# Softmax attention: the transposed maximum into spare columns of a score bank, the next maximum ahead of the division, weighing one unit behind at the end of each step

**Profiler page.** How to read it: one execution, slowest core, us unless ns; L and a number is a source line. 1 busy time by engine, 2 the same in 40 slices (tenths; PEclk the granted TensorE clock), 3 DMA queues, 4 the chain that set the end, 5 groups by cost and what they waited for, 6 DMA issues and landing times.

```text
span 654.5 us, 14690 instructions
## 1 busy us (share of the span) xinstructions
PE 541.3 (83%) x5758; PEld 446.9 (68%) x5759; DVE 220.9 (34%) x567; ACT 172.0 (26%) x441; POOL 162.2 (25%) x240
## 2 busy tenths in 40 slices
PE   4599898764039999908979999999989899999990
PEld 2466578654039999904657888888635889999990
DVE  2372101685201222153144443333433334343323
ACT  2226560210013333303531111212211123333230
POOL 6213210030762333311032111111045012222221
PEclk9899997955559999957995555555789889999996
DMA  8999513020211222177000000000312001111105
GB/s 233 253 278 222 220 61 136 2 73 0 71 60 43 60 60 60 42 244 309 1 4 2 2 2 3 2 2 3 145 42 77 7 25 49 42 43 43 42 30 171
DMA packets 30529, 51.77 MB, mean 79 GB/s; under 512 B 4300, under 2 KB 25059, under 8 KB 29329
## 3 DMA queue, kind: packets, MB, share of 16 engines
q1 hardware_dynamic: 25873, 41.73, 20.9%
q0 software_dynamic: 4608, 9.35, 4.8%
HBM read 36.87 MB, written 14.21 MB: 78 GB/s over the span
## 4 chain that ended last, share of the span: by engine, by line
PE 74%; DVE 8%; issue 6%; DMA 5%; ACT 3%; POOL 3%; SPq 1%; DVEq 0%; POOLq 0%; ACTq 0%
PE PS L1485 10%; PE PS L1465 7%; PE PS L1470 7%; PE PS L1701 5%; PE PS L1475 4%; DMA arena<-in_wt 4%; PE PS L1585 3%; PE PS L1543 3%; PE PS L1654 3%; PE PS L1276 2%; POOL Xs L465 2%; PE PS L1450 2%; PE PS L1687 2%; PE PS L1301 2%; PE PS L1649 2%
## 5 line engine op out<-in xcount | busy, mean ns | idle before, releaser
L481 POOL DMA_INDIRECT Ys<-arena,dest x50 | 48.9, 979 | 147.3 <-ACT arena L655 146.3
L1485 PE MATMUL PS<-arena 128*128 x400 | 73.3, 327 | 0.0
L1044 DVE COPY arena<-arena 96x1024 f32 (+1 forms) x50 | 41.2, 825 | 82.8 <-PE PS L1465 78.1
L1485 PEld LDWEIGHTS PS<-arena 128*128 128x128 f32 x400 | 63.9, 190 | 0.4 <-issue 0.3
L648 ACT ACTIVATE arena<-PS 128x512 f32<-128x512 f32 x50 | 30.0, 599 | 107.7 <-PE PS L1475 67.8
L1465 PE MATMUL PS<-arena 96*128 96x128 f32 x400 | 52.4, 287 | 1.0 <-ACT arena L637 1.0
L1465 PEld LDWEIGHTS PS<-arena 96*128 96x128 f32 x400 | 51.1, 203 | 1.9 <-ACT arena L637 1.9
L1470 PE MATMUL PS<-arena 128*128 128x128 f32 x400 | 50.6, 281 | 1.6 <-ACT arena L641 1.6
L1470 PEld LDWEIGHTS PS<-arena 128*128 128x128 f32 x400 | 49.0, 197 | 2.4 <-ACT arena L641 2.3
L1450 PE MATMUL PS<-ident,arena 128*96 128x128 f32 (+1 forms) x100 | 21.4, 297 | 32.4 <-DMA arena<-Xs 30.7
L465 POOL DMA_INDIRECT Xs<-xnd,place x36 | 35.4, 985 | 44.1 <-DVE place L1000 33.7
(11 more groups left out here) (223 smaller groups left out, 948.1 us busy)
## 6 DMA issues: line engine op xcount, KB each, us to landing
arena<-in_m_w SPq DMA_DIRECT2D x8, 1152.0 KB, 11.6
arena<-in_m_w SPq DMA_DIRECT2D x8, 896.0 KB, 8.9
arena<-Xs SPq DMA_DIRECT2D x50, 96.5 KB, 1.9
Xs<-blank SPq DMA_DIRECT2D x4, 1158.0 KB, 13.0
arena<-in_wt SPq DMA_DIRECT2D x4, 960.0 KB, 18.2
arena<-Ys SPq DMA_DIRECT2D x16, 192.0 KB, 3.9
arena<-in_xT SPq DMA_DIRECT2D x4, 512.0 KB, 13.0
wsh<-in_sh_w SPq DMA_DIRECT2D x1, 1408.0 KB, 15.1
```

Source lines behind the costliest of these rows:

```text
L481: pool.indirect_dma_start(out=Ys, out_offset=bass.IndirectOffsetOnAxis(ap=dest[:, j % 4:j % 4 + 1], axis=0), in_=ys[:, j % 2, :], in_offse ...
L1044: V.tensor_copy(ws[k][0:RW[k], z, :], arena[0:RW[k], bass.ds(e + (WBASE[k]), W1[k])]).then_inc(staged[k], 1)
L1485: last = mm(PS[:, 4 + z, 0:C], hact[:, z, 128 * it:128 * it + 128], w, start=(it == 0), stop=(it == HT - 1))
```

**Old kernel.**

- time, median of 3: 656.16 us
- profiled execution: 656.23 us, span 654.5 us, mean granted clock 0.809
- PE / PEld busy: 541.3 us (83%) / 446.9 us (68%)
- DVE / ACT / POOL busy: 220.9 / 172.0 / 162.2 us
- attention units, 329 to 458 us: PE busy 125.52 us of 129.00

**Computes.**

```python
def _L1_attn_ref(x, W_attn, W_proj):       # x: (8, 141, 192)
    qkv = x @ W_attn
    q, k, v = jnp.split(qkv, 3, axis=-1)   # each to (8, 12, 141, 16)
    ...
    att = jnp.einsum('bhqd,bhkd->bhqk', q, k) * scale
    att = att * causal + (1.0 - causal) * jnp.asarray(MASK_VALUE, dtype=x.dtype)
    att = jax.nn.softmax(att, axis=-1)
    y = jnp.einsum('bhqk,bhkd->bhqd', att, v)
    return y.transpose(0, 2, 1, 3).reshape(B, T, C) @ W_proj
...
h = h + _L1_attn_ref(_layernorm(h, axis=-1), L1_attn_W_attn, L1_attn_W_proj)
```

**Change tried.** TensorE's order in a step becomes: the transpose of unit u's maximum, the mask and the scores of unit u+1, the turned scores of unit u, the transpose or projection for the next stage, and last the weighing of unit u-1. VectorE's order becomes: the maximum of unit u+1, the addition of a projection, the division of unit u-1. The transposed maximum goes to columns 384 and on of bank 2, one of the score banks, and its reuse waits on ScalarE's copy (`nt_sb`) and no more on a division (`att1`). The work for the next stage moves one step earlier, so that there are 26 steps. No matmul, copy or reduction is added or taken away.

```diff
-        PROJECT_AT = {5: 0, 7: 1, 9: 2, 11: 3, 15: 4, 19: 5, 21: 6, 25: 7, 26: 8}
+        PROJECT_AT = {4: 0, 6: 1, 8: 2, 10: 3, 14: 4, 18: 5, 20: 6, 24: 7, 25: 8}
...
-        TURN_AT = {16: 0, 17: 1, 18: 2, 20: 3, 23: 4, 24: 5}
+        TURN_AT = {15: 0, 16: 1, 17: 2, 19: 3, 22: 4, 23: 5}
...
-                A(negT[:, u % 2, 0:P], PS[0:HC, 6 + (u + 1) % 2, 256:256 + P], ACT.Copy).then_inc(nt_sb, 1)
+                A(negT[:, u % 2, 0:P], PS[0:HC, 2, 384:384 + P], ACT.Copy).then_inc(nt_sb, 1)
...
             row_max(0)
             for u in range(STEPS):
-                if 2 <= u < AFTER_UNITS + 2:
-                    divide(u - 2)
                 if u + 1 < AFTER_UNITS:
                     row_max(u + 1)
                 if u in PROJECT_AT:
...
+                if 1 <= u < AFTER_UNITS + 1:
+                    divide(u - 1)
...
                 if u >= 1:
                     pe.wait_ge(mx_set, u)
+                    pe.wait_ge(nt_sb, u)
...
                 pe.wait_ge(mx_set, u + 1)
-                if u >= 3:
-                    pe.wait_ge(att1, u - 2)
-                nc.tensor.transpose(PS[0:HC, 6 + (u + 1) % 2, 256:256 + P], negm[0:P, u % 2, :], ident[0:P, 0:P]).then_inc(nt_ps, 1)
+                if u >= 1:
+                    pe.wait_ge(nt_sb, u)
+                nc.tensor.transpose(PS[0:HC, 2, 384:384 + P], negm[0:P, u % 2, :], ident[0:P, 0:P]).then_inc(nt_ps, 1)
...
                 pe.wait_ge(p_mask, u + 1)
...
+                if u >= 2:
+                    pe.wait_ge(att1, u - 1)
...
                     turn_max(u)
                 if u + 1 < AFTER_UNITS:
                     causal(u + 1)
-                if 2 <= u < AFTER_UNITS + 2:
-                    weigh(u - 2)
+                    scores(u + 1)
+                if u < AFTER_UNITS:
+                    scores_turned(u)
                 if u in TURN_AT or u in PROJECT_AT:
...
-                if u + 1 < AFTER_UNITS:
-                    scores(u + 1)
-                if u < AFTER_UNITS:
-                    scores_turned(u)
+                if 1 <= u < AFTER_UNITS + 1:
+                    weigh(u - 1)
```

More of the change, by code:

```diff
@@ L266, in done_by @@
             return 2 * NEED[t]
-        PROJECT_AT = {5: 0, 7: 1, 9: 2, 11: 3, 15: 4, 19: 5, 21: 6, 25: 7, 26: 8}
+        PROJECT_AT = {4: 0, 6: 1, 8: 2, 10: 3, 14: 4, 18: 5, 20: 6, 24: 7, 25: 8}
         STEPS = max(PROJECT_AT) + 1
-        STATS_AT = {6: 0, 8: 1, 10: 2, 12: 3, 16: 4, 20: 5}
-        POWER_AT = {12: [0, 1, 2, 3], 20: [4, 5]}
-        SCALE_AT = {13: 0, 14: 1, 16: 2, 17: 3, 22: 4, 23: 5}
+        STATS_AT = {5: 0, 7: 1, 9: 2, 11: 3, 15: 4, 19: 5}
+        POWER_AT = {11: [0, 1, 2, 3], 19: [4, 5]}
+        SCALE_AT = {12: 0, 13: 1, 15: 2, 16: 3, 21: 4, 22: 5}
         NORMED = 6
-        TURN_AT = {16: 0, 17: 1, 18: 2, 20: 3, 23: 4, 24: 5}
+        TURN_AT = {15: 0, 16: 1, 17: 2, 19: 3, 22: 4, 23: 5}
         LATE = [[6, 7], [8]]
@@ L732, in _ @@
                 if u in TURN_AT:
-                    tp_evac(TP_ATT1 + TURNS.index(TURN_AT[u]), TURN_AT[u], xnT, 6 + (u + 1) % 2)
+                    tp_evac(TP_ATT1 + TURNS.index(TURN_AT[u]), TURN_AT[u], xnT, 6 + u % 2)
                 if u < AFTER_UNITS:
@@ L1149, in _ @@
                     dve.wait_ge(y1_ps, t + 1)
-                    V.tensor_tensor(out=H[0:P, t, :], in0=PS[0:P, 6 + (u + 1) % 2, 0:C], in1=H[0:P, t, :], op=ALU.add).then_inc(h3, 1)
+                    V.tensor_tensor(out=H[0:P, t, :], in0=PS[0:P, 6 + u % 2, 0:C], in1=H[0:P, t, :], op=ALU.add).then_inc(h3, 1)
+                if 1 <= u < AFTER_UNITS + 1:
+                    divide(u - 1)
                 if u in STATS_AT:
@@ L1632, in weigh @@
                 pe.wait_ge(p_mask, u + 1)
[L1633 to L1638, removed]
+                if u >= 2:
+                    pe.wait_ge(att1, u - 1)
+                if u in PROJECT_AT:
+                    pe.wait_ge(h3, PROJECT_AT[u] + 1)
+                if u in TURN_AT:
+                    pe.wait_ge(tp_out, TP_ATT1 + TURNS.index(TURN_AT[u]) + 1)
                 for c0, ones_ in ((0, False), (128, True)):
@@ L1669, in _ @@
                     causal(u + 1)
-                if 2 <= u < AFTER_UNITS + 2:
-                    weigh(u - 2)
+                    scores(u + 1)
+                if u < AFTER_UNITS:
+                    scores_turned(u)
                 if u in TURN_AT or u in PROJECT_AT:
-                    if u >= 3:
-                        pe.wait_ge(att1, min(u - 2, AFTER_UNITS))
-                    if u < AFTER_UNITS:
-                        pe.wait_ge(nt_sb, u + 1)
+                    pe.wait_ge(att1, min(u - 1, AFTER_UNITS))
                 if u in TURN_AT:
@@ L1680, in _ @@
                     pe.wait_ge(xn_ready[3], b + 1)
-                    turn(TP_ATT1 + TURNS.index(b), b, xn, ROWS[b], 6 + (u + 1) % 2)
+                    turn(TP_ATT1 + TURNS.index(b), b, xn, ROWS[b], 6 + u % 2)
                 if u in PROJECT_AT:
@@ L1686, in _ @@
                     for c in range(2):
-                        last = mm(PS[0:P, 6 + (u + 1) % 2, 0:C], attT1[:, c, OFF[t]:OFF[t] + P], wproj1[:, c, :], start=(c == 0), stop=(c == 1))
+                        last = mm(PS[0:P, 6 + u % 2, 0:C], attT1[:, c, OFF[t]:OFF[t] + P], wproj1[:, c, :], start=(c == 0), stop=(c == 1))
                     last.then_inc(y1_ps, 1)
-                if u + 1 < AFTER_UNITS:
-                    scores(u + 1)
-                if u < AFTER_UNITS:
-                    scores_turned(u)
+                if 1 <= u < AFTER_UNITS + 1:
+                    weigh(u - 1)
             def hidden_shared(s, first=0, count=HT):
```

**Predicted.** TensorE at half clock was taken to bound the attention from about 343 us, a loop of waits the image steps before; 3.5 us of waits go, clock effects either way, tail cancels: net about 3 us, 653.0 us (648.5 to 657.5).

**Effect.** The changed kernel took 675.47 us, the median of 4 executions (671.53 to 678.22), against 655.45 us (652.64 to 658.44, 4 executions) of the kernel before on the same chip: a ratio of 1.03 with a 95% interval of 1.0225 to 1.0376. In a later series on one chip it was 674.50 us against 649.28 us, 1.0378 (1.0341 to 1.0416). The change made the kernel slower, by 3.0% and 3.8%. (In that series one of 13 executions of the kernel before took 603.82 us at a mean granted clock of 0.901, where the others lay between 647.27 and 653.59 us at 0.802 to 0.817.)

A forecast was written before the change was run, and what follows sets the result against it.

The forecast's parts named there:

- The copy of the maximum is covered by mask and scores.: In each step, ScalarE's copy of the transposed maximum is hidden behind mask and scores; no size given.
- The strongest way to the other side: Denser image steps bring the clock's fall forward; ScalarE reading bank 2 delays each step; about 660 us; slower overall 0.10.
- 3.5 us of waits of the transpose for the row maximum go.: Image steps at full clock: 5 waits of TensorE's weight loads, longest 0.9 us, are removed, saving 3.5 us.
- The new order's own risk: In each step, a weighing one unit behind awaits the probabilities' mask; looks just covered by the step's own matmuls.
- The tail cancels.: At the tail, a wait before the last weighing goes, but the last projection directly follows the last division; these cancel.

**Why the prediction was wrong.**

It forecast 653.0 us, slightly faster, in a range of 648.5 to 657.5 us, and gave "slower by over 0.5%" a chance of 0.10; the kernel took 675.5 us, against 655.5 us before. (The softmax attention is done in 24 units, 8 image units and then 16 text units; for each, VectorE takes the row maximum of the scores, TensorE transposes it and ScalarE copies it out. `causal` writes the mask of a unit.)

**The main cause** is one wait in the diff. The transposed maximum now lies in bank 2, one of the banks that the next unit's mask is written into, and so the mask waits until ScalarE has copied the maximum out (`pe.wait_ge(nt_sb, u)` in `causal`). The index misleads: in step u `causal` is called for unit u+1, so the copy that it waits for is that of unit u, whose transpose TensorE issued immediately before. 23 times TensorE stands idle for a round trip to ScalarE, 10.0 us of matmul waits in the trace, and a plain text step grows from 5.40 to 6.00 us. Runs in both directions show it. With the maximum in bank 5, where the mask needs no such wait, the changed kernel took 653.75 us in place of 674.50 us on one chip. With nothing but the wait added, the kernel before went from 647.78 to 670.98 us. And with the wait kept but the transpose issued ahead of the weighing, so that the copy runs beneath it, the changed kernel took 653.65 us on the chip where the kernel before took 647.78 us.

The profiles of the changed kernel and of the kernel before on one chip lie 24.3 us apart. About 13 us of that are this wait (8.9 us between the row maxima of the text units, 4.1 us between those of the image units). About 4 us come with a clock that falls earlier. 4.7 us lie behind the last row maximum, and with the maximum in bank 5 they are gone too. The last 2.5 us lie ahead of the first row maximum, where another pair of profiles has only 0.2 us.

Point by point:

1. *"The copy of the maximum is covered by mask and scores."* This step failed. It was true of the consumer of the copy, the turned scores, and not of the bank: the mask, which was to do the covering, itself waits for the copy. The diff said so in one line. Between the ninth and the last row maximum, all at the half clock, 15 text steps took 98.12 us in place of 89.26 us, 0.59 us more each; in the image units the same waits took 4.1 us (34.86 us, against 30.74 us with bank 5). The Trainium skill, page "PSUM — Partial Sum Buffer", section "PSUM bank collisions raise a hardware error", says that accesses by two engines to one bank and quadrant must be kept apart by a semaphore even if their columns differ. No run here let them overlap, so none shows a collision; by that rule spare columns of a bank are no spare room, and the wait could not simply be dropped, only covered or moved to another bank.
2. *The strongest way to the other side, ScalarE reading bank 2 while TensorE writes it and a fall of the clock that comes forward, about 660 us.* It had the right place, the wrong form and too small a price: the wait in the diff holds the two apart, and holding them apart is the cost. The clock did fall early, 2.8 us behind the first row maximum in place of 12.8 us. But it fell as early in the kernel with bank 5, whose image units took 4.1 us more than before the change and whose text units took the same (89.11 against 89.26 us). So within the attention the early fall, with what waits those image units still have, accounts for some 4 us of the 25 us, not for the main part.
3. *3.5 us of waits of the transpose for the row maximum go.* They did go but for one of 0.9 us, in the first step. That one was never there to be won, since ahead of the first maximum stands no division; and the 3.5 us were waits of the weight loads, where the matmuls themselves waited 2.6 us in 4 cases. So the term was too large from the start, and it brought no time at all. But for 0.3 us, these waits had stood at the full clock or just as it fell: two image steps wholly at that clock took 2.92 us each, with a wait of 0.76 us in them. The changed kernel has left that clock after 3 us, and with bank 5 an image step at the half clock takes 3.73 us in which TensorE has no idle time. A wait that exists only at the full clock is worth nothing if the clock falls.
4. *The new order's own risk, a weighing one unit behind that would wait for the masked probabilities.* It was judged rightly: with bank 5 the text units took 89.11 us against 89.26 us, so the order costs nothing there. It brings nothing either, since TensorE had no idle time to win there, as the prediction said.
5. *The tail cancels.* The waits do not cancel one for one: the last two projections wait 1.0 and 1.1 us for a division, and the one wait that went was 0.6 us. It makes no difference in the time: with bank 5, which has the same two waits, the stretch from the last row maximum to the end took 208.6 us, against 209.2 us before the change.

**What stays open.** From the last row maximum to the end, the changed kernel took 213.9 us against 209.2 us before and 208.6 us with bank 5. These 4.7 us repeat in both pairs of profiles. They go along with the clock: in the 32 us behind the last maximum its mean was 0.55, against 0.64 both before and with bank 5, and in the next 30 us 0.86 against 0.94 and 1.00. With the transpose ahead of the weighing it was 0.56 and 1.00, and that stretch took 210.2 us. Why the clock comes back later was not tried, nor why it falls earlier. The new order is not needed for the early fall: with nothing but the wait added to the kernel before, the clock fell 3.5 us behind the first row maximum. Every variant that fell that early has TensorE wait at least once more than the kernel before in its first steps, the one with bank 5 by its own new wait for the first exponential (0.8 us), so these runs do not tell whether the new order alone would bring the fall forward.

**What to carry to other kernels.**

A free range of columns in a PSUM bank is not free while the bank's owner is about to write: count the bank, not the columns, and ask what the writing engine's next instruction is. When a diff adds a wait, write down which unit's event it waits for after the call's own index shift, and how far back that event was issued; a wait on something issued just before lays the round trip bare, here 0.6 us a step, and with 1.6 us of other work between it cost 0.7 us over 15 text steps together. Waits seen in a stretch at full clock cannot be booked as gain if the stretch itself may run at the half clock.

**What the runs showed of the hardware.**

The round trip TensorE to ScalarE to TensorE for a small transpose was the same in the text steps looked at: in the second profile of the changed kernel 0.77 us from the start of the transpose (388.11, and again 394.11) to the start of the waiting mask (388.88 and 394.88), and 0.77 us in its first profile (405.13 to 405.90). Of these the copy itself was 0.23 us.

The granted clock has two levels in these traces, 1.00 and 0.50; a value between them is the mean of a stretch that holds both. The Trainium skill, page "TensorE: Matmul & The Clock Gate", section "Part 1: The HAM clock gate (the "warmup" mystery)", says the same of a single core, and that a busy TensorE is the one that gets the full clock. Here the measurement differs: from the fall of the clock to the last row maximum, in the second profile of the kernel before, TensorE was busy for 102.84 of 103.00 us and had 0.50 throughout. Its rows are the stretch at full clock ahead of the fall and the one behind it:

```profile
322.30:335.20 12.90, 10.25 (x362) 7.86 (x362) 6.78 (x12) 4.84 (x11) 4.27 (x8) 1.00 0.01 4
335.20:438.20 103.00, 102.84 (x1620) 85.39 (x1623) 40.06 (x79) 16.64 (x54) 14.65 (x24) 0.50 0.01 2
```

Both stretches consist of matmuls on 32-row or 32-column tiles with a few others between (342 of 362 matmuls, and 1512 of 1620), so that kind alone does not tell the full clock from the half; what does was not tried.
